# A block's three products in two PSUM banks of their own, in the first two layers of a graph network kernel

## The chip, the cores and the metric

One NeuronCore of a Trainium2 chip runs the whole program. The metric is device time in microseconds (us) for one execution; the kernel before was run three times, with a median of 4966.76 us. One further execution was recorded by the hardware profiler, and every row in this document comes from that one. PE is TensorE's matmul stream and PEld its weight loads, ACT is ScalarE, DVE is VectorE, POOL is GpSimd, SP is SyncE (it issues DMAs here).

## What is computed

Four message-passing layers over one graph of 6250 nodes and 206250 edges with 128 features per node. The first three are a relational graph network with 8 edge types, the fourth has 5 types and a gate.

```python
def _rgcn_layer(h, W, src, dst, rel, norm, activation):
    t = jnp.einsum('nd,rdo->rno', h, W)
    msg = t[rel, src] * norm
    agg = jax.ops.segment_sum(msg, dst, num_segments=N_NODES)
    return agg if activation is None else activation(agg)

h = _rgcn_layer(x, W_in, src, dst, edge_type_8, norm, relu)
h = _rgcn_layer(h, W_hid, src, dst, edge_type_8, norm, relu)
h = _rgcn_layer(h, W_out, src, dst, edge_type_8, norm, None)
x = layernorm(x + h)
x = layernorm(x + gated_layer(x, ..., edge_type_5))
```

## The kernel before, in words

The nodes are cut into 64 blocks of 98 (BS, NB). A first stage of about 1000 us sorts the edges into tables, and beside it computes, for each block, the products that the first layer needs. The code calls this pass layer -1. Then come the layers 0, 1, 2 and 3.

Each layer runs over 17 batches of edges (BATCHES), each batch in 16 steps u (STEPS). Most messages are summed per source node first and the weights are applied to the sum; edges that find no slot there ("spills") take a row of a table in DRAM that holds h times every weight matrix, 98 x 1024 numbers per block. POOL fetches such rows by indirect DMA (L682). So the table of a layer has to be written before POOL can begin on that layer. It is written block by block out of the layer before it.

In the step u of layer 0 or 1, PE does in this order (`body`, L1664): a gather for a step five ahead (`gather`, matmuls L1617, banks 0 and 2 by turns), `sum_spills` (L1661, bank 6), `sum_tiles` (L1638, bank 4), every fourth step `apply_weights` (L1648, bank 5), and then one stage of finishing a block of nodes (`fin_end`, L1479). There are four stages to a block, one in each of four steps:

- stage 0, `turn_block` (L1448): the block's sums, which ACT has just passed through Relu into `h_t` (`relu_block`, L767), are transposed into `turn`, 128 columns of bank 7 (L1471). ACT copies them to `h_even` or `h_odd`, from where the next layer gathers (`turned_block`, L786).
- stages 1 to 3, `multiply` (L1432) with c = 0, 1, 2: the block times 384, 384 and 256 columns of the weights of the next layer (L1441, two matmuls each in the trace), into `product`, the other 384 columns of the same bank 7. ACT copies each to `rows_out` (`keep_rows`, L807); after the third it issues the DMA that writes the block's rows of the table (L812).

ACT's order in a step is: copy a gather (L916), in stage 0 `relu_block`, copy the tile sums (L924), and then in stage 0 `turned_block` and in the others `keep_rows`.

Since all of this goes through one bank, PE waits before each write. Before the transpose: for `h_ready` (the Relu), for `rows_kept` (all products so far are copied) and for `h_saved` (the previous block's transpose is copied). Before a product: for `rows_kept` up to the chunk just ahead of it, and for c = 0 also for `h_saved` of this block's own transpose.

During the batches i >= 2 of a layer, four blocks are finished in each batch, so that 60 of 64 are done when the last batch ends. The last four blocks (60 to 63) come after it (`hybrid_layer`, L1683, L943): there the four stages of each block follow each other with nothing between them, and ACT does relu, copy of the transpose, three copies of products and the DMA for each block in turn. Below, this stretch is called the tail of a layer. The next layer's first gather that needs the last blocks, and POOL's first indirect DMA, come behind it. SP loads the next weights into `wbuf` at the beginning of the tail (L466).

The layers 2 and 3 finish their blocks differently (`fin_norm`, with a normalisation); layer 2 computes its products in bank 7 too.

Of the kernel before, what the change touches and what calls it, by code (L numbers as in the profile page):

```python
# [8 lines left out]
ACT = mybir.ActivationFunctionType  # L9
# [12 lines left out]
BS, NB = 98, 64  # L22
# [41 lines left out]
def gnn_program(nc, x, src, dst, type5, type8, edge_w, w_in, w_hid, w_out, w_gated, gate_w, gate_b, bias, out):  # L64
# [9 lines left out]
    with ExitStack() as ctx:  # L74
        def sb(name, shape, dt=f32, of=ctx):
            return of.enter_context(nc.sbuf_tensor(name, shape, dt))

        def sem(name):
            return ctx.enter_context(nc.semaphore(name))
# [15 lines left out]
        wbuf = [sb(f"wbuf{i}", [P, R0 * D]) for i in range(2)]  # L95
        rows_out = [sb(f"rows_out{i}", [P, R0 * D]) for i in range(2)]
        h_t = [sb(f"h_t{i}", [P, BS]) for i in range(2)]
# [84 lines left out]
        banks = ctx.enter_context(nc.psum_tensor("banks", [P, 8, 512], f32))  # L182
# [5 lines left out]
        product, turn = last_bank[:, 0:384], last_bank[:, 384:512]  # L188
# [72 lines left out]
        h_saved = sem("h_saved")  # L261
# [6 lines left out]
        rows_kept = sem("rows_kept")  # L268
# [69 lines left out]
        def adds_before(layer, i, u):  # L338
            if isinstance(i, int) and i == 0:
                here = max(u // 4 * 8 - 8 + min(u % 4, 2) * 4, 0) + (max(u - 2, 0) + 1) // 2  # L340
            else:
                here = i * ADDS + (u // 4 * 8 + min(u % 4, 2) * 4 + (u + 1) // 2 - CARRIED)
            return here + layer * BATCHES * ADDS

        def block_number(layer, b):
            return b + (layer + 1) * NB

        def chunk_number(layer, b, c):
            return b * 3 + ((layer + 1) * 3 * NB + c) if layer < 2 else b * 2 + (9 * NB + c)
# [11 lines left out]
        def nodes(b):  # L361
            return bass.ds(b * BS, BS)

        def wait(engine, semaphore, count):
            if not isinstance(count, int) or count > 0:
                engine.wait_ge(semaphore, count)  # L366
# [363 lines left out]
        def _(act):  # L730
# [58 lines left out]
            def keep_rows(layer, blk, c):  # L789
                b, half, j = blk  # L790
                buf, n = j % 2, chunk_number(layer, b, c)
                act.wait_ge(multiplied, n + 1)
                if c == 0:
                    wait(act, rows_stored[buf], half * 16 + (layer + 1) * (16 * NB // 2))
                if layer == 2:
                    if c == 0:
                        nc.scalar.activation(gates[buf][:, :], product[0:BS, 256:256 + R1], ACT.Sigmoid).then_inc(gates_ready, 1)
                        act.wait_ge(gates_ready, b + 1)
                        nc.scalar.activation(h_odd[:, bass.ds(b, 1), D:D + R1].rearrange("p o r -> p (o r)"),
                                             gates[buf][:, :], ACT.Copy).then_inc(gates_saved, 1)  # L800
                    for r in ((3, 4), (0, 1, 2))[c]:
                        last = nc.scalar.activation(rows_out[buf][0:BS, r * D:(r + 1) * D],
                                                    product[0:BS, r % 3 * D:(r % 3 + 1) * D], ACT.Copy,
                                                    scale=gates[buf][:, r:r + 1])
                else:
                    first, end = CHUNKS[c]
                    last = nc.scalar.activation(rows_out[buf][0:BS, first:end], product[0:BS, 0:end - first], ACT.Copy)  # L807
                last.then_inc(rows_kept, 1)
                if c == (1 if layer == 2 else 2):
                    cols = R1 * D if layer == 2 else R0 * D  # L810
                    act.wait_ge(rows_kept, n + 1)
                    act.dma_start(table_rows[(layer + 1) % 2][nodes(b), 0:cols], rows_out[buf][0:BS, 0:cols]  # L812
                                  ).then_inc(rows_stored[buf], 16)
# [27 lines left out]
            def fin_begin(layer, blk, old, stage, own):  # L841

                if layer < 2:
                    if stage == 0:
                        relu_block(layer, blk, own)
                    return
                if stage == 0 and layer == 2 and old:
                    keep_rows(layer, old, 0)
                if stage == 2:
                    root_block(layer, blk)  # L850
                if stage == 3:
                    norm_block(layer, blk)
                    if layer == 2:
                        turned_norm(layer, blk)
# [74 lines left out]
            def body(layer, i, half, par, fin, first=False):  # L929
                for u in range(STEPS):  # L930
                    j, stage = u // 4, u % 4
                    blk, own = quad_block(i - 2, j), adds_before(layer, i, 0 if j == 0 else 4)
                    old = None if first and j == 0 else block_before(i - 2, j)
                    rows = kept(layer, i, half, par, u)
                    if rows:
                        keep_gather(*rows)
                    if fin:
                        fin_begin(layer, blk, old, stage, own)
                    keep_sums(layer, i, u)
                    if fin:  # L940
                        fin_end(layer, blk, old, stage, own)
# [45 lines left out]
        def _(dve):  # L987
# [303 lines left out]
            def add_before(layer, i, u, starts):  # L1291

                if u >= 2:
                    k = u // 2 - 1
                    start = starts[4 if u % 4 == 0 else 8] if starts else first_nodes(i, 0, 1)[0]
                    add_spill(layer, i, k, adds_before(layer, i, u), start)
                elif not (isinstance(i, int) and i == 0):
                    add_spill(layer, i - 1, SB - 1, adds_before(layer, i, u), starts[4])
# [132 lines left out]
        def _(pe):  # L1431
            def multiply(layer, blk, c):  # L1432
                b, half, j = blk
                n = chunk_number(layer, b, c)
                pe.wait_ge(h_ready, block_number(layer, b) + 1)
                wait(pe, rows_kept, n)
                if c == 0 and 0 <= layer < 2:
                    pe.wait_ge(h_saved, b + (layer * NB + 2))
                first, end = (GATED_CHUNKS if layer == 2 else CHUNKS)[c]
                logits = layer == 2 and c == 0  # L1440
                last = nc.tensor.matmul(product[0:BS, 0:end - first], h_t[j % 2][:, :], wbuf[(layer + 1) % 2][:, first:end],  # L1441
                                        start=True, stop=not logits)
                if logits:
                    last = nc.tensor.matmul(product[0:BS, 256:256 + R1], ident[0:BS, 0:BS], gate_b_all[0:BS, :],
                                            start=False, stop=True)
                last.then_inc(multiplied, 1)

            def turn_block(layer, blk):  # L1448
                b, half, j = blk
                buf, m = j % 2, block_number(layer, b)  # L1450
                if layer < 2:
                    wait(pe, rows_kept, chunk_number(layer, b, 0))
                if layer == 2:
                    pe.wait_ge(rows_kept, chunk_number(layer, b, 0) - 1)
                if layer < 0:
                    pe.wait_ge(x_loaded[buf], half * 16 + 16)
                    wait(pe, h_ready, m)
                    nc.tensor.transpose(turn[:, 0:BS], res[buf][:, :], ident[0:BS, 0:BS]).then_inc(turned, 1)
                    return
                if layer == 2:  # L1460
                    pe.wait_ge(agg_ready, b + 1)
                    pe.wait_ge(h_ready, m)
                    pe.wait_ge(h_saved, 2 * NB + 1)
                    nc.tensor.transpose(turn[0:BS, :], h_t[buf][:, :], ident[:, :]).then_inc(turned, 1)
                    return
                pe.wait_ge(h_ready, m + 1)
                if layer < 2:
                    pe.wait_ge(h_saved, b + (layer * NB + 1))
                else:
                    wait(pe, y_ready, b + (layer - 2) * NB)  # L1470
                nc.tensor.transpose(turn[0:BS, :], h_t[buf][:, :], ident[:, :]).then_inc(turned, 1)  # L1471
# [295 lines left out]
```

## Time and profile before

| what | value |
|---|---|
| median of 3 runs | 4966.76 us (4964.65 to 4969.6) |
| the profiled execution, its own time | 4959.46 us |
| its span, first to last instruction | 4957.7 us |
| PE matmul busy | 4155.7 us, 84% of the span |
| ACT busy | 2311.1 us, 47% |
| DVE busy | 3181.4 us, 64% |
| POOL busy | 2849.7 us, 57% |
| mean granted TensorE clock | 0.903 |

The granted clock is a share of full speed: 1.00 is 2.4 GHz and 0.50 is 1.2 GHz. A line of the timeline gives the start, the duration, the engine, the line of the kernel, the operation, its output and inputs, how many instructions are merged, and in brackets how long the engine had been idle and what ended that idle time. A line of the groups gives busy time in us and the mean ns of one, and after the second bar the idle time just ahead of these instructions.

### The profile page before, as it was taken

How to read it: one execution, taken by the hardware profiler on the slowest of the kernel's cores; microseconds unless marked ns; L12 is line 12 of the kernel's file. 1: busy time of each engine (PE TensorE's matmuls, PEld its weight loads, DVE VectorE, ACT ScalarE, POOL GpSimd, SP SyncE). 2: the span in 40 equal slices, each digit the busy share in tenths (PEclk: the TensorE clock that was granted, in tenths of full speed). 3: DMA queues.
4: the chain of work that ended last, by engine and by line, in shares of the span. 5: the costliest groups of instructions: out<-in, count | busy, mean ns of one | idle time of the engine just before them, and what ended most of it. 6: DMA issues, size and time to landing. Idle time of an engine off the chain costs nothing. (4 is left out here: it accounts for less than half of the span.)

```text
span 4957.7 us, 117843 instructions
## 1 busy us (share of the span) xinstructions
PE 4155.7 (84%) x32743; PEld 3664.7 (74%) x32743; DVE 3181.4 (64%) x8555; ACT 2311.1 (47%) x7472; POOL 2849.7 (57%) x2761
## 2 busy tenths in 40 slices
PE   3565555599999998899999989988888878889987
PEld 2333333389889896898988968888888868888886
DVE  7999999855555553555555535655556646666764
ACT  1112111155555554455555544766667644444442
POOL 0000000067777774777777747766667647777775
PEclk7666676699999998999999989999999979999997
DMA  2111111188888886888888868877778858888885
GB/s 60 41 41 45 40 37 40 32 262 264 268 264 264 262 270 181 239 269 264 264 256 261 271 182 238 247 232 233 234 232 244 231 157 244 243 239 244 248 243 132
DMA packets 698815, 993.90 MB, mean 200 GB/s; under 512 B 137689, under 2 KB 463608, under 8 KB 698136
## 3 DMA queue, kind: packets, MB, share of 16 engines
q1 hardware_dynamic: 568056, 707.96, 44.6%
q0 software_dynamic: 87104, 178.43, 16.3%
q10 hardware_dynamic: 42976, 99.56, 5.9%
q8 instruction: 291, 4.77, 0.4%
q14 instruction: 388, 3.18, 0.2%
HBM read 596.92 MB, written 385.44 MB: 198 GB/s over the span
## 5 line engine op out<-in xcount | busy, mean ns | idle before, releaser
L682 POOL DMA_INDIRECT gathered<-table,rows_now x2720 | 2819.1, 1036 | 1269.0 <-issue 935.2
L1638 PE MATMUL banks<-code_hot,tiles 128*128 128x128 f32 x8704 | 1233.4, 286 | 18.7 <-DMA tiles<-fetched_rows 14.5
L1638 PEld LDWEIGHTS banks<-code_hot,tiles 128*128 128x128 f32 x8704 | 1081.5, 195 | 21.9 <-DMA tiles<-fetched_rows 15.6
L916 ACT ACTIVATE g_out<-banks,scales 128x128 f32<-128x128 f32 x3264 | 930.7, 375 | 190.8 <-ACT rows_out L807 69.6
L924 ACT ACTIVATE acc_sb<-banks 128x256 f32<-128x256 f32 x1088 | 417.8, 384 | 1288.2 <-PE banks L1638 1273.6
L1661 PE MATMUL banks<-spill_hot,gathered 128*128 128x64 f32 x5440 | 770.4, 270 | 78.9 <-DMA gathered<-table,rows_now 74.9
L1661 PEld LDWEIGHTS banks<-spill_hot,gathered 128*128 128x128 f32 x5440 | 727.9, 196 | 116.6 <-DMA gathered<-table,rows_now 88.2
L1289 DVE TENSOR_TENSOR sums<-sums,banks 128x16 f32 x2176 | 371.3, 171 | 685.6 <-PE banks L1648 459.7
L1230 DVE TENSOR_TENSOR code_hot<-iota,codes 128x512 f32<-128x512 f32 x1088 | 746.5, 686 | 2.2 <-PE banks L1638 1.3
L1441 PE MATMUL banks<-wbuf,h_t 128*98 128x384 f32 (+2 forms) x1408 | 618.2, 525 | 40.9 <-ACT rows_out L807 26.2
L1648 PE MATMUL banks<-acc_sb,wbuf 128*128 128x128 f32 x3944 | 531.6, 289 | 142.8 <-ACT acc_sb L924 83.2
L1648 PEld LDWEIGHTS banks<-acc_sb,wbuf 128*128 128x128 f32 x3944 | 479.2, 198 | 221.7 <-issue 121.8
L1617 PE MATMUL banks<-h_odd,src_hot 98*128 98x128 f32 (+1 forms) x4352 | 609.3, 285 | 2.8 <-ACT g_out L916 1.8
L1617 PEld LDWEIGHTS banks<-h_odd,src_hot 98*128 98x128 f32 x4352 | 571.1, 199 | 40.1 <-issue 24.2
L1617 PE MATMUL banks<-h_even,src_hot 98*128 98x128 f32 x4352 | 589.5, 280 | 13.1 <-DVE src_hot L1220 9.3
L1617 PEld LDWEIGHTS banks<-h_even,src_hot 98*128 98x128 f32 x4352 | 552.8, 196 | 50.3 <-issue 23.2
L1220 DVE TENSOR_SCALAR src_hot<-src_line,part_f 98x512 f32<-98x512 bf16 x1088 | 534.1, 491 | 66.5 <-PE banks L1617 60.8
L807 ACT ACTIVATE rows_out<-banks 98x384 f32<-98x384 f32 (+1 forms) x576 | 262.4, 455 | 532.6 <-PE banks L1441 527.0
L1282 DVE TENSOR_TENSOR sums<-sums,banks 128x64 f32 x544 | 120.5, 222 | 601.7 <-PE banks L1661 394.7
L663 POOL CAST rowf<-raw_i 96x512 f32<-96x512 int32 x17 | 24.5, 1438 | 788.1 <-DMA raw_w<-in_edge_weight 786.7
L916 ACT ACTIVATE g_out<-banks,slot_gate 128x128 f32<-128x128 f32 x1088 | 309.9, 371 | 62.6 <-DVE slot_gate L1267 52.8
L1441 PEld LDWEIGHTS banks<-wbuf,h_t 128*98 128x98 f32 x1408 | 215.6, 186 | 85.4 <-issue 43.7
(162 smaller groups left out, 3182.5 us busy)
## 6 DMA issues: line engine op xcount, KB each, us to landing
fetched_rows<-g_out SPq DMA_DIRECT2D x1088, 256.0 KB
tiles<-fetched_rows SPq DMA_DIRECT2D x1088, 256.0 KB
src_line<-cell_src SPq DMA_DIRECT2D x272, 392.0 KB
table<-rows_out ACTq DMA_DIRECT2D x192, 392.0 KB
gathered<-table,rows_now POOLq DMA_INDIRECT x2720
table<-rows_out ACTq DMA_DIRECT2D x64, 245.0 KB
res<-in_x SPq DMA_DIRECT2D x126, 49.0 KB
h_odd<-hrow ACTq DMA_DIRECT2D x64, 49.0 KB
```

The lines of the kernel that those rows point to most:

```text
L682: nc.gpsimd.indirect_dma_start(gathered[:, s, :], None, tables[layer % 2][0:NPAD * R0, :], bass.IndirectOffsetOnAxis(ap=rows_now[now][:, k ...
L807: last = nc.scalar.activation(rows_out[buf][0:BS, first:end], product[0:BS, 0:end - first], ACT.Copy)
L916: last = nc.scalar.activation(g_out[u % 4][:, k, :], fetch_ps(layer, u, k)[:, 0:D], ACT.Copy, scale=scale)
L924: nc.scalar.activation(acc_sb[u // 4 % 2][:, :, u % 4 * 2:u % 4 * 2 + 2, :].rearrange("p r g w -> p g r w"), acc[:, 0:2 * CODES].rearrange ...
L1220: nc.vector.tensor_scalar(src_hot[u % 2][:, :], src_line[u // 4][:, u % 4, :], part_f[0:BS, 0:1], None, ALU.is_equal).then_inc(src_hot_rea ...
L1230: nc.vector.tensor_tensor(code_hot[u % 2][:, :, :], iota1[:, :].unsqueeze(1).to_broadcast([P, 4, CODES]), codes[par][:, 4 * u:4 * u + 4].u ...
L1289: nc.vector.tensor_tensor(at, at, w_ps[:, g % 8 * WIN:(g % 8 + 1) * WIN], ALU.add).then_inc(added, 1)
L1441: last = nc.tensor.matmul(product[0:BS, 0:end - first], h_t[j % 2][:, :], wbuf[(layer + 1) % 2][:, first:end], start=True, stop=not logits)
L1617: last = nc.tensor.matmul(fetch_ps(layer, u, k), src_hot[u % 2][:, k * P:(k + 1) * P], h_rows[layer % 2][:, 4 * u + k, 0:D + R1 if layer = ...
L1638: last = nc.tensor.matmul(acc[:, at:at + CODES], tiles[:, u % TILES, a, :], code_hot[u % 2][:, a, :], start=(a % 2 == 0), stop=(a % 2 == 1))
L1648: last = nc.tensor.matmul(w_ps[:, 0:P], w[:, r * D:(r + 1) * D], acc_sb[o % 2][:, r, :, :], start=(r == 0), stop=(r == rels - 1))
L1661: nc.tensor.matmul(window[:, 0:SWIN], gathered[:, a % RING, :], spill_hot[k % 2][:, q, :], start=(q == 0), stop=(q == PT - 1)).then_inc(sp ...
```

## The change

In layers 0 and 1 the products no longer go to bank 7. Chunk 0 goes to bank 1, chunk 1 to bank 3 and chunk 2 to bank 1 again; `turn` stays alone in bank 7. The waits are adapted. The transpose no longer waits for `rows_kept`. The product c = 0 no longer waits for its block's `h_saved`, and waits until all earlier chunks are copied, as it did. The product c = 1 waits only for the previous block's chunk 1, which was the last user of bank 3; c = 2 waits only for this block's chunk 0. The order of instructions on every engine stays as it was, and so do their number and sizes, the DMAs among them. Layers -1, 2 and 3 are untouched.

```diff
+        def product_of(layer, c):
+
+            return banks[:, (1, 3, 1)[c], 0:384] if layer in (0, 1) else product
+
...
                     first, end = CHUNKS[c]
-                    last = nc.scalar.activation(rows_out[buf][0:BS, first:end], product[0:BS, 0:end - first], ACT.Copy)
+                    last = nc.scalar.activation(rows_out[buf][0:BS, first:end], product_of(layer, c)[0:BS, 0:end - first],
+                                                ACT.Copy)
...
                 pe.wait_ge(h_ready, block_number(layer, b) + 1)
-                wait(pe, rows_kept, n)
-                if c == 0 and 0 <= layer < 2:
-                    pe.wait_ge(h_saved, b + (layer * NB + 2))
+                if layer in (0, 1):
+                    pe.wait_ge(rows_kept, (n, n - 2, n - 1)[c])
+                else:
+                    wait(pe, rows_kept, n)
...
-                last = nc.tensor.matmul(product[0:BS, 0:end - first], h_t[j % 2][:, :], wbuf[(layer + 1) % 2][:, first:end],
+                last = nc.tensor.matmul(product_of(layer, c)[0:BS, 0:end - first], h_t[j % 2][:, :], wbuf[(layer + 1) % 2][:, first:end],
...
-                if layer < 2:
+                if layer < 0:
                     wait(pe, rows_kept, chunk_number(layer, b, 0))
```

## Rows read from the trace of the kernel before

**Rows 1.** The page, busy time of each engine over the span.
```profile
PE 4155.7 (84%) x32743; PEld 3664.7 (74%) x32743; DVE 3181.4 (64%) x8555; ACT 2311.1 (47%) x7472; POOL 2849.7 (57%) x2761
```

**Rows 2.** Groups by line and shape, layer 0's batches, 1115 to 1915 us.
```profile
L1638 PE MATMUL banks<-code_hot,tiles 128*128 128x128 f32 x1880 | 260.8, 282 | 0.0
L1617 PE MATMUL banks<-h_even,src_hot 98*128 98x128 f32 x1775 | 235.6, 276 | 0.0
L1441 PE MATMUL banks<-wbuf,h_t 128*98 128x384 f32 x232 | 93.8, 486 | 0.0
```

**Rows 3.** Groups by line, layer 1's batches, 2090 to 2895 us.
```profile
L1441 PE MATMUL banks<-wbuf,h_t 128*98 128x384 f32 x348 | 129.0, 452 | 0.0
```

**Rows 4.** Timeline, tail of layer 0: one whole block (61) and the next one's begin.
```profile
1953.79 0.28 ACT L767 ACTIVATE h_t<-sums 128x98 f32<-128x98 f32 x1 [0.48 <-ACT rows_out L807]
...
1954.18 0.42 PE L1471 MATMUL banks<-ident,h_t 128*98 128x128 f32 x1 [1.29 <-ACT rows_out L807]
1954.63 0.28 ACT L786 ACTIVATE h_odd<-banks 98x128 f32<-98x128 f32 x1 [0.56 <-PE banks L1471]
...
1955.06 1.57 PE L1441 MATMUL banks<-wbuf,h_t 128*98 128x384 f32 x2 [0.46 <-ACT h_odd L786]
1956.67 0.49 ACT L807 ACTIVATE rows_out<-banks 98x384 f32<-98x384 f32 x1 [1.75 <-PE banks L1441]
...
1957.30 1.57 PE L1441 MATMUL banks<-wbuf,h_t 128*98 128x384 f32 x2 [0.67 <-ACT rows_out L807]
1958.91 0.49 ACT L807 ACTIVATE rows_out<-banks 98x384 f32<-98x384 f32 x1 [1.75 <-PE banks L1441]
...
1959.54 1.14 PE L1441 MATMUL banks<-wbuf,h_t 128*98 128x256 f32 x2 [0.67 <-ACT rows_out L807]
1960.72 0.38 ACT L807 ACTIVATE rows_out<-banks 98x256 f32<-98x256 f32 x1 [1.32 <-PE banks L1441]
...
1961.58 0.28 ACT L767 ACTIVATE h_t<-sums 128x98 f32<-128x98 f32 x1 [0.48 <-ACT rows_out L807]
```

**Rows 5.** Timeline: each tail's first Relu and last product copy, and POOL's next start.
```profile
1946.13 0.29 ACT L767 ACTIVATE h_t<-sums 128x98 f32<-128x98 f32 x1 [3.16 <-DVE sums L1289]
...
1976.30 0.38 ACT L807 ACTIVATE rows_out<-banks 98x256 f32<-98x256 f32 x1 [1.32 <-PE banks L1441]
...
1980.44 0.95 POOL L682 DMA_INDIRECT gathered<-table,rows_now  x1 [56.47 <-DMA table<-rows_out]
...
2923.88 0.28 ACT L767 ACTIVATE h_t<-sums 128x98 f32<-128x98 f32 x1 [2.98 <-DVE sums L1289]
...
2953.20 0.38 ACT L807 ACTIVATE rows_out<-banks 98x256 f32<-98x256 f32 x1 [1.32 <-PE banks L1441]
```

**Rows 6.** Stretches: us, busy time of each engine (instructions), granted clock, DMA share, GB/s.
```profile
1943.70:1946.40 2.70, 0.00 (x0) 0.00 (x0) 1.39 (x8) 0.27 (x1) 0.00 (x0) 1.00 0.76 229
1953.80:1961.60 7.80, 4.70 (x7) 1.37 (x7) 0.21 (x1) 1.94 (x6) 0.00 (x0) 0.50 0.16 51
1976.70:1981.00 4.30, 4.30 (x22) 4.30 (x21) 0.97 (x2) 2.29 (x8) 0.56 (x1) 0.50 0.46 154
1982.00:1988.00 6.00, 4.21 (x33) 3.68 (x31) 4.09 (x8) 3.74 (x15) 4.78 (x5) 1.00 0.78 210
```

**Rows 7.** Line L1441 from 1915 to 1980 us: ns min/median/max of one matmul.
```profile
L1441 PE MATMUL banks<-wbuf,h_t x36: 379/715/932, 1918.8 to 1975.6; 128*98 128x384 f32 x24, 128*98 128x256 f32 x12
```

**Rows 8.** Timeline, PE at a granted clock of 1.00: transpose, gather, and two products.
```profile
1371.61 0.27 PE L1471 MATMUL banks<-ident,h_t 128*98 128x128 f32 x1
...
1371.72 1.06 PE L1617 MATMUL banks<-h_even,src_hot 98*128 98x128 f32 x8
...
1918.79 0.81 PE L1441 MATMUL banks<-wbuf,h_t 128*98 128x384 f32 x2
...
1940.31 0.59 PE L1441 MATMUL banks<-wbuf,h_t 128*98 128x256 f32 x2
```

**Rows 9.** The load of the next weights: its issue, and its size with us to landing.
```profile
1943.61 0.37 SPq L466 DMA_DIRECT2D wbuf<-in_L_gnn_W_out  x1
...
wbuf<-in_L_gnn_W_out SPq DMA_DIRECT2D x1, 512.0 KB, 4.0
```

## The prediction

> **What bounds the kernel now.** I read the page first: PE is busy for 84% of the span and no other engine for more than 64% [rows 1]. Then I looked at the products alone, because they are all that the change touches, by stage. While the batches of layer 0 run, PE never stands idle ahead of a product: 0.0 us over 232 matmuls of 384 columns [rows 2], and 0.0 over all 348 in layer 1 [rows 3]. A step's gather and tile sums lie between two products, so ACT has copied the one long before PE comes to the next. The waits that the change removes are therefore over before they are asked for, in the batches.
>
> The tails are different. In one block of a tail [rows 4] PE and ACT take turns and never overlap: transpose, copy, product, copy, product, copy, product, copy, next Relu. From Relu to Relu it is 1961.58 - 1953.79 = 7.79 us. The tail of layer 0 lasts from 1946.13 to 1976.30 + 0.38, which is 30.55 us; that of layer 1 from 2923.88 to 2953.20 + 0.38, 29.70 us [rows 5]. Nothing hides this: POOL stood idle for 56.47 us until the last rows of the table had landed, and began the next layer 1980.44 - 1976.68 = 3.76 us after the last copy [rows 5]. So what a tail loses, the next layer's start gains.
>
> PE is at half clock in there. It had no matmul from 1943.70 to 1946.40, and then a granted clock of 0.50, 1.2 GHz, with 4.70 us of matmul in a block of 7.80 [rows 6]. It ran at 0.50 on through a stretch in which it was busy all of the time, 4.30 of 4.30 us, and at 1.00 in the stretch behind that [rows 6].
>
> **The change, part by part.**
>
> *Batches, layers 0 and 1: nothing.* No instruction is added or moved and no DMA; SP's and POOL's queues are the same. Cover: the step's other matmuls. If that cover were gone, a product would wait at most for its predecessor's copy, as in a tail.
>
> *Transpose without the wait for `rows_kept`: nothing.* It still needs this block's Relu, which stands behind the previous block's last copy in ACT's queue [rows 4].
>
> *Tails: products no longer wait for the copy just ahead.* I lay out one block, from Relu start as 0, with durations of rows 4. The transpose starts at 0.39 (1954.18 - 1953.79). ACT copies it while PE goes on.
>
> At 1.2 GHz: at full clock the matmul behind a transpose starts 0.11 us after it [rows 8]; doubled, 0.22, so product 0 starts at 0.61 and ends at 2.18 (1.57). Copy 0 runs 2.22 to 2.71. One matmul of the pair takes 0.93 [rows 7], so the two start 1.57 - 0.93 = 0.64 apart. Product 1 follows without a wait, at 0.61 + 1.28 = 1.89, and ends at 3.46; copy 1 runs 3.50 to 3.99. Product 2 needs copy 0 (2.71, and 0.14 from there to PE's start, as 1957.16 to 1957.30) and a free PE (3.17): 3.17 to 4.31. Copy 2 runs 4.35 to 4.73. The next Relu comes 0.48 later, for the DMA's issue in between: 5.21. A block saves 7.79 - 5.21 = 2.58.
>
> At 2.4 GHz: the pair takes 0.81, its halves start 0.81 - 0.49 = 0.32 apart, the short product takes 0.59 [rows 2, 8]. Product 0 is 0.50 to 1.31, copy 0 1.35 to 1.84, product 1 1.14 to 1.95, copy 1 1.99 to 2.48, product 2 1.98 to 2.57, copy 2 2.61 to 2.99, next Relu 3.47.
>
> A tail is three blocks and a fourth up to its last copy. All at 1.2 GHz: 3 x 5.21 + 4.73 = 20.36, which gains 10.19 and 9.34, together 19.5. All at 2.4 GHz: 3 x 3.47 + 2.99 = 13.40, which gains 17.15 and 16.30, together 33.4. The clock that the new tail gets is in no row. PE would now stream from 0.39 to 4.31 of 5.21 us at 1.2 GHz, without a gap, where it had a gap behind each product; that lies between the old block (0.50 throughout) and the unbroken stretch behind which 1.00 came back, and is near to neither. So I take the middle, 26.5, as some blocks at each level, and keep both ends.
>
> A rule of the Trainium skill speaks against this: "TensorE: Matmul & The Clock Gate", in its section on a second failure mode of the gate ("psum-queue depth-cycling"), says that going round PSUM banks left PE with small pauses, and the clock swinging between its two levels. By it the clock would not hold the higher level, and the sum would be nearer to 19.5. No row here shows banks taken by turns in a tail.
>
> *What is late next.* In a block, ACT: its copies 1 and 2, the DMA's issue and the next Relu. Behind the tail: POOL's start, still the landing of the last rows; a block's DMA lands in less than the 3.76 us above, about the shortest block, so they don't queue up. The next weights are issued at 1943.61 and land 4.0 us later [rows 9], some 12 us ahead of even the shortest tail's end.
>
> *A price that no row shows* is PE writing to banks 1 and 3 in these layers. The gathers' bank pair 0 and 2 and bank 4 take 276 and 282 ns for the same 128 columns [rows 2], so I take none; the bounds are none, and what the slower rival names.
>
> **The sum.** The profiled execution took 4959.46 us (its span 4957.70 and 1.76 around it); less 26.5 it is 4932.96. It lies 7.3 under the median of the runs, so I make the forecast against the median: 4966.76 - 26.5 = 4940.3.
>
> **The rivals.**
>
> *Low clock throughout.* Both tails stay at 1.2 GHz: 4966.76 - 19.5 = 4947.3. For it: 0.50 in every later block of the old tail. Against: PE is busy for 3.9 of 5.2 us now, not 4.7 of 7.8. The rule on bank cycling that was cited above from the Trainium skill would make it so.
>
> *High clock throughout.* The clock doesn't fall at all or returns at once: 4966.76 - 33.4 = 4933.4. Against: in layer 0 it falls after an idle stretch ahead of the tail, which the change leaves as it is.
>
> *The gain is hidden.* The next layer's start waits for something else, and the time stays at 4966.8, within 0.2%. Against: POOL's releaser is the table's DMA [rows 5], and the weights are early [rows 9].
>
> *Slower: writes to banks 1 and 3 cost more.* Place: the products in the batches, 348 in each of two layers, 696 matmuls on a PE that has no slack there. Price: from 0.052 us more on each (696 x 0.052 = 36.4, less 26.5, is 9.9 or 0.2%) it decides; at 0.1 us more the time is 4966.8 + 69.6 - 26.5 = 5009.9. Against: the like durations in banks 0, 2 and 4 [rows 2].
>
> *The change does not do what it says*, if the waits let PE run no further ahead than before: the time of the hidden case, and counted there. The counts in the diff allow product 1 as soon as product 0 is issued, so I give it little.
>
> **How the numbers follow.** Forecast with a mixed clock 0.58, low clock 0.18, high clock 0.14, hidden 0.07, slower 0.03. What a measurement of this kernel can tell from no change is about 0.2%, or 9.9 us. The first three are all faster by more: faster 0.90, same 0.07, slower 0.03. The range runs from the high-clock case less 3 us, for the spread of the runs shown (4964.65 to 4969.6), to the low-clock case and 5 us, for that spread and for some of the gain lost on the way: 4930 to 4952.
>
> **What would show each step.** In the changed profile: L1441's idle time in the batches still 0.0. In the tails, the third product pair starting behind copy 0, two pairs back to back before it, and Relu to Relu between 3.5 and 5.2 us instead of 7.79. The granted clock of the tails says which of the three clock cases it was. POOL's idle time before the next layer's first DMA falls by 10 to 17 us, twice. The forecast is wrong if that idle time falls and the next tail comes no earlier, if a product in the batches takes over 486 ns, or if Relu to Relu stays over 6 us.

## The result and the profile after

The changed kernel takes 4937.94 us in the median of 5 runs (4930.92 to 4946.8); the kernel before takes 4966.76 in the median of 5 runs on the same chip (4964.5 to 4969.6). The ratio is 0.9941 with a 95% interval of 0.9930 to 0.9952: 28.8 us less. Two later sets of runs of the changed kernel, on other occasions, gave 0.9945 (0.9928 to 0.9962) and 0.9942 (0.9928 to 0.9957).

Busy times barely moved. This is the first part of the page of the changed kernel, against [rows 1]:

```profile
PE 4134.2 (84%) x32743; PEld 3653.5 (74%) x32743; DVE 3180.4 (64%) x8555; ACT 2311.0 (47%) x7472; POOL 2841.7 (58%) x2761
```

The kernel does the same work; PE's 21.5 us less come with a mean granted clock of 0.910 instead of 0.903. In the batches nothing changed either. These are the products there (layer 0 from 1115 to 1925 us by line and shape, then layer 1 from 2080 to 2895 us by line, all shapes together; L1447 is the line that was L1441), against [rows 2, 3]. The last line is from the kernel before: layer 1 from 2090 to 2895 us by line and shape.

```profile
L1447 PE MATMUL banks<-wbuf,h_t 128*98 128x384 f32 x234 | 95.3, 489 | 0.0
...
L1447 PE MATMUL banks<-wbuf,h_t 128*98 128x384 f32 x353 | 131.2, 453 | 0.0
...
L1441 PE MATMUL banks<-wbuf,h_t 128*98 128x384 f32 x232 | 94.5, 489 | 0.0
```

There is no idle time ahead of a product before, and none after. In layer 0 a matmul of 384 columns takes 489 ns into banks 1 and 3, against 486 into bank 7; but in layer 1 of the kernel before it took 489 into bank 7 too, so 3 ns are no price of the banks.

The tails are where the time went. The timeline of the tail of layer 0, against [rows 4]: some lines of block 61, and those of block 62.

```profile
1957.96 0.28 ACT L771 ACTIVATE h_t<-sums 128x98 f32<-128x98 f32 x1 [0.48 <-ACT rows_out L811]
...
1958.54 3.33 PE L1447 MATMUL banks<-wbuf,h_t 128*98 128x384 f32 x6
...
1962.78 0.29 ACT L771 ACTIVATE h_t<-sums 128x98 f32<-128x98 f32 x1 [0.48 <-ACT rows_out L811]
...
1963.12 0.32 PE L1477 MATMUL banks<-ident,h_t 128*98 128x128 f32 x1 [1.24 <-ACT h_t L771]
...
1963.27 2.12 PE L1447 MATMUL banks<-wbuf,h_t 128*98 128x384 f32 x6
1963.47 0.28 ACT L790 ACTIVATE h_odd<-banks 98x128 f32<-98x128 f32 x1 [0.41 <-PE banks L1477]
...
1964.11 0.49 ACT L811 ACTIVATE rows_out<-banks 98x384 f32<-98x384 f32 x1 [0.37 <-PE banks L1447]
...
1964.72 0.25 PEld L1447 LDWEIGHTS banks<-wbuf,h_t 128*98 128x98 f32 x2 [0.64 <-issue]
1964.76 0.49 ACT L811 ACTIVATE rows_out<-banks 98x384 f32<-98x384 f32 x1 [0.15 <-PE banks L1447]
1965.43 0.38 ACT L811 ACTIVATE rows_out<-banks 98x256 f32<-98x256 f32 x1 [0.18 <-PE banks L1447]
...
1966.29 0.29 ACT L771 ACTIVATE h_t<-sums 128x98 f32<-128x98 f32 x1 [0.48 <-ACT rows_out L811]
```

All six matmuls of a block's three products now stand in one unbroken group behind the transpose, where there were three groups of two with 0.46 to 0.67 us of idle time ahead of each. ACT waits for a product 0.37, 0.15 and 0.18 us instead of 1.75, 1.75 and 1.32. PE's wait ahead of the transpose is still there, 1.24 us where it was 1.29. The order of work is the same; the waits ahead of the products went, and in block 62 the matmuls also run at the higher clock. From Relu to Relu it is 4.82 us for block 61 and 3.51 for block 62, where it was 7.79.

The idle time ahead of the products from 1915 to 1990 us, which holds the last of them in the batches and the whole tail, was 7.2 us and is 0.1 (before, then after):

```profile
L1441 PE MATMUL banks<-wbuf,h_t 128*98 128x384 f32 (+1 forms) x36 | 21.7, 700 | 7.2 <-ACT rows_out L807 5.4 <-ACT h_odd L786 1.8
...
L1447 PE MATMUL banks<-wbuf,h_t 128*98 128x384 f32 (+1 forms) x38 | 16.7, 559 | 0.1
```

The ends of both tails, against [rows 5]; the last line is from the kernel before, POOL's first DMA behind the tail of layer 1:

```profile
1953.54 0.28 ACT L771 ACTIVATE h_t<-sums 128x98 f32<-128x98 f32 x1 [3.16 <-DVE sums L1294]
...
1968.95 0.38 ACT L811 ACTIVATE rows_out<-banks 98x256 f32<-98x256 f32 x1 [0.18 <-PE banks L1447]
...
1973.09 0.94 POOL L686 DMA_INDIRECT gathered<-table,rows_now  x1 [44.59 <-DMA table<-rows_out]
...
2912.64 0.28 ACT L771 ACTIVATE h_t<-sums 128x98 f32<-128x98 f32 x1 [2.98 <-DVE sums L1294]
...
2928.05 0.38 ACT L811 ACTIVATE rows_out<-banks 98x256 f32<-98x256 f32 x1 [0.18 <-PE banks L1447]
...
2932.49 0.94 POOL L686 DMA_INDIRECT gathered<-table,rows_now  x1 [43.64 <-DMA table<-rows_out]
...
2957.34 0.94 POOL L682 DMA_INDIRECT gathered<-table,rows_now  x1 [58.62 <-DMA table<-rows_out]
```

Both tails take 15.79 us, from 30.55 and 29.70: 14.76 and 13.91 us less, 28.67 together. POOL starts 3.76 and 4.06 us after the last copy, where before it was 3.76 both times, and still waits for the table's DMA: nothing else took over, and the next layer starts earlier by what the tail lost, but for the 0.30 us in layer 1.

The profiled execution itself took 4935.65 us, 23.8 less than the profiled one of before, and not 28.67: from layer 0's first Relu to the tail's first Relu it took 829.9 us (1123.65 to 1953.54), where that of before took 823.1 (1123.06 to 1946.13). The experiments tell whether that belongs to the change.

The clock, in stretches of the changed kernel, against [rows 6] (us, busy time of PE, PEld, DVE, ACT, POOL with instructions, granted clock, DMA share, GB/s): the stretch without a matmul ahead of the tail, then the blocks 60, 61 and 62, and block 63 up to the tail's last copy.

```profile
1951.10:1953.50 2.40, 0.00 (x0) 0.00 (x0) 1.38 (x8) 0.00 (x0) 0.00 (x0) 1.00 0.77 228
1953.54:1957.96 4.42, 3.18 (x7) 1.30 (x7) 0.21 (x1) 1.93 (x6) 0.00 (x0) 0.62 0.18 55
1957.96:1962.78 4.82, 3.58 (x7) 1.62 (x7) 0.21 (x1) 1.93 (x6) 0.00 (x0) 0.64 0.26 83
1962.78:1966.29 3.51, 2.25 (x7) 0.90 (x7) 0.21 (x1) 1.93 (x5) 0.00 (x0) 1.00 0.36 114
1966.29:1969.33 3.04, 2.67 (x13) 1.67 (x14) 1.60 (x4) 1.93 (x5) 0.00 (x0) 1.00 0.42 132
```

It falls in block 60, as it did before; but it is back during block 61, and stays at 1.00, 2.4 GHz, until the tail is over. Before, it stayed at 0.50 to the tail's end.

### The profile page after: what moved, and what is told of

It reads as the page before. It is cut to its first block, busy times and chain, and to the rows that moved or that the text cites. A ratio compares the mean times of both kernels' runs of the same rounds, so it can differ in the third digit from the quotient of the medians.

```text
span 4933.7 us, 117683 instructions
## 1 busy us (share of the span) xinstructions
PE 4134.2 (84%) x32743; PEld 3653.5 (74%) x32743; DVE 3180.4 (64%) x8555; ACT 2311.0 (47%) x7472; POOL 2841.7 (58%) x2761
## 4 chain that ended last, share of the span: by engine, by line
PE 55%; POOL 10%; DVE 10%; issue 10%; ACT 6%; DMA 5%; ACTq 1%; DVEq 1%; SPq 0%; POOLq 0%
PE banks L1644 14%; PE banks L1623 14%; POOL gathered L686 10%; PE banks L1654 8%; PE banks L1667 8%; PE banks L1447 8%; DMA gathered<-table,rows_now 3%; DVE prod L1056 2%; DVE spill_key L1102 2%; ACT g_out L921 1%; PE banks L1566 1%; PE banks L1535 1%; DVE ko L1047 1%; ACT rows_out L806 1%; DVE cell_rhs L1071 1%
## 5 line engine op out<-in xcount | busy, mean ns | idle before, releaser
L1447 PE MATMUL banks<-wbuf,h_t 128*98 128x384 f32 (+2 forms) x1408 | 607.0, 518 | 27.4 <-ACT rows_out L811 16.2
L1447 PEld LDWEIGHTS banks<-wbuf,h_t 128*98 128x98 f32 x1408 | 215.3, 184 | 60.8 <-issue 19.1
```

Source lines behind the costliest of these rows:

```text
L1447: last = nc.tensor.matmul(product_of(layer, c)[0:BS, 0:end - first], h_t[j % 2][:, :], wbuf[(layer + 1) % 2][:, first:end], start=True, st ...
```

## The experiments

The theory: the waits between a product and the copy ahead of it, in the eight blocks of the two tails, are the whole of the gain; the clock multiplies it; nothing happens in the batches and nothing is given back in the next layer. Rivals: the banks themselves, a gain that the next layer gives back, or one single wait that holds everything. Each kernel below ran beside the kernel before on the same chip.

### Banks without the waits

```diff
-                if layer in (0, 1):
-                    pe.wait_ge(rows_kept, (n, n - 2, n - 1)[c])
-                else:
-                    wait(pe, rows_kept, n)
+                wait(pe, rows_kept, n)
+                if c == 0 and 0 <= layer < 2:
+                    pe.wait_ge(h_saved, b + (layer * NB + 2))
...
-                if layer < 0:
+                if layer < 2:
                     wait(pe, rows_kept, chunk_number(layer, b, 0))
```

> The products go to banks 1, 3, 1 in layers 0 and 1, and every wait stays as in the kernel before. Theory (the gain is the waits that fall away in the two tails): time as before, 4966.8 within 0.2%, Relu to Relu in a tail 7.8 us, POOL idle before layers 1 and 2 56 to 59 us. Rival (the banks themselves matter): a gain or a loss with the waits unchanged; if half of the 28.8 us came from the banks, 4952. Second rival (the batches of layers 0 and 1 run differently with other banks): first Relu to the tail's first Relu away from 823 and 829 us by more than the 7 us by which two executions already differ.

Measured: ratio 1.0000 (0.9989 to 1.0012). Tails of 29.84 and 29.83 us. One block of the tail, as a stretch:

```profile
1968.44:1976.24 7.80, 4.70 (x7) 1.37 (x7) 0.21 (x1) 1.94 (x6) 0.00 (x0) 0.50 0.16 51
```

It is the block of before to the digit [rows 6]. So the banks are worth nothing by themselves, and cost nothing, to within 6 us. The second rival's sign did appear: layer 0 took 832.5 us from its first Relu to the tail's (1121.17 to 1953.71), over 7 us more than the 823.1 of before. But this stretch varies without the change too. It took 827.9 in the kernel before with idle products ahead of its tails (below), whose batches are untouched, and 823.9 in the next kernel, which has the change in layer 0; over all thirteen profiles it lies between 823.1 and 832.5. The same stretches of both layers together are 1652.0 and 1661.7 us in the two profiles with the old batches, and 1650.9 to 1656.9 in the ten with the new banks in both layers. So the 6.8 us of the first profile are no price of the change.

### Layer 0 alone

```diff
-            return banks[:, (1, 3, 1)[c], 0:384] if layer in (0, 1) else product
+            return banks[:, (1, 3, 1)[c], 0:384] if layer == 0 else product
...
-                if layer in (0, 1):
+                if layer == 0:
                     pe.wait_ge(rows_kept, (n, n - 2, n - 1)[c])
                 else:
                     wait(pe, rows_kept, n)
+                if c == 0 and layer == 1:
+                    pe.wait_ge(h_saved, b + (layer * NB + 2))
...
-                if layer < 0:
+                if layer < 2 and layer != 0:
                     wait(pe, rows_kept, chunk_number(layer, b, 0))
```

> The change in layer 0 alone; layer 1 has the bank and the waits of the kernel before. Theory (each tail gains by itself, and nothing is given back): the tail of layer 0 takes 13.4 to 20.4 us (15.8 in the changed kernel), that of layer 1 29.7, and the time is half-way, 4966.8 - 14.4 = 4952. Rival (the first tail's gain is lost in the next layer, or only one of them counts): 4938 or 4967.

Measured: ratio 0.9967 (0.9954 to 0.9980), 16.4 us less than 4964.34. The two tails as stretches:

```profile
1952.19:1967.06 14.87, 10.73 (x34) 4.90 (x35) 2.23 (x7) 7.72 (x20) 0.00 (x0) 0.89 0.32 100
2911.69:2942.36 30.67, 19.22 (x31) 6.45 (x32) 2.23 (x7) 7.71 (x20) 0.00 (x0) 0.51 0.14 42
```

Half of the change gives half of the gain, and a shorter first tail is not paid back in the layer behind it: from the last copy of the first tail to the second tail's first Relu it took 944.6 us (1967.06 to 2911.69), and 947.2 in the kernel before.

### Which waits: two half-way kernels

First only product 0 is let go ahead of the transpose's copy, and each product still waits for the one just ahead:

```diff
-                if layer in (0, 1):
-                    pe.wait_ge(rows_kept, (n, n - 2, n - 1)[c])
-                else:
-                    wait(pe, rows_kept, n)
+                wait(pe, rows_kept, n)
```

> Banks as in the change, and the waits for the transpose's copy fall away, but each product still waits until the product just ahead is copied. Theory (the gain is mostly products running ahead of copies): only the copy of the transpose comes off the path. At 1.2 GHz, by the durations before: product 0 starts 0.61 after Relu's start instead of 1.27, so Relu to Relu is 7.79 - 0.66 = 7.1, the two tails gain 5 us, 4962. If the clock came back to 2.4 GHz in the tail, 4.9 us a block and 4943. Rival (the wait for the transpose's copy is what held the tail): most of the 28.8 us, about 4940, at Relu to Relu near 4.

Measured: ratio 0.9983 (0.9973 to 0.9994), 8.4 us less. Timeline of one block in the tail of layer 0:

```profile
1955.75 0.28 ACT L771 ACTIVATE h_t<-sums 128x98 f32<-128x98 f32 x1 [0.48 <-ACT rows_out L811]
...
1956.33 1.49 PE L1444 MATMUL banks<-wbuf,h_t 128*98 128x384 f32 x2
...
1958.49 1.57 PE L1444 MATMUL banks<-wbuf,h_t 128*98 128x384 f32 x2 [0.67 <-ACT rows_out L811]
...
1962.78 0.28 ACT L771 ACTIVATE h_t<-sums 128x98 f32<-128x98 f32 x1 [0.48 <-ACT rows_out L811]
```

7.03 us from Relu to Relu (7.1 expected), with 0.67 us of idle time left ahead of each later product. The clock falls in the first block of each tail (0.52 in layer 0; 0.71 in layer 1, where that block takes 5.80) and is at 0.50 in all blocks behind it. Then the other way round: products 1 and 2 run ahead, and product 0 waits again for the transpose's copy.

```diff
                 else:
                     wait(pe, rows_kept, n)
+                if c == 0 and 0 <= layer < 2:
+                    pe.wait_ge(h_saved, b + (layer * NB + 2))
```

> The change, with one wait put back: product 0 waits until the block's transpose is copied. Theory: products 1 and 2 still run ahead, so at 1.2 GHz product 0 runs 1.27 to 2.84 after Relu's start, product 1 2.55 to 4.12, product 2 3.83 to 4.97, next Relu 5.87: 1.9 us a block saved, 15 us in the two tails, 4952; at 2.4 GHz 4.1 a block and 4938. Rival (the wait put back is the main one): 4962 or more.

Measured: ratio 0.9957 (0.9943 to 0.9971), 21.3 us less. A block whose products ran partly at each level:

```profile
1964.30 0.29 ACT L771 ACTIVATE h_t<-sums 128x98 f32<-128x98 f32 x1 [0.48 <-ACT rows_out L811]
...
1965.42 2.77 PE L1449 MATMUL banks<-wbuf,h_t 128*98 128x384 f32 x6 [0.46 <-ACT h_odd L790]
...
1969.09 0.29 ACT L771 ACTIVATE h_t<-sums 128x98 f32<-128x98 f32 x1 [0.48 <-ACT rows_out L811]
```

And a block of layer 1's tail at 0.50 throughout, as a stretch:

```profile
2932.28:2938.13 5.85, 4.15 (x7) 1.67 (x7) 0.21 (x1) 1.93 (x6) 0.00 (x0) 0.50 0.22 69
```

One gap of 0.46 us is left, and a block takes 4.2 to 5.9 us, with the clock at 0.69 and 0.66 over the two tails. So most of the gain is products running ahead of copies, and the transpose's wait is the smaller part. At 1.2 GHz the two add up: a block saves 7.79 - 7.03 = 0.76 us with the one and 7.79 - 5.85 = 1.94 with the other, 2.70 together, where the prediction's layout gave 2.58 for the whole change. In time they add up too, 8.4 and 21.3 against 28.8. By their tails they fall short of it, 6.2 and 19.9 us against 28.7 in the first profile of the change and more in the others. What is missing goes with the clock: in both tails of the change it came back to 1.00 and stayed there, while with one gap of 0.46 us left it went up and down between blocks (1.00, 0.67, 0.50 and 0.57 in layer 1), and with two of 0.67 it stayed at 0.50.

### The clock

Four idle products on PE ahead of each tail, into bank 1, which product 0 overwrites. They add to the work, and nobody reads them.

```diff
                 apply_weights(layer, BATCHES - 1, 3, adds_before(layer, BATCHES - 1, 14))
+                if layer < 2:
+                    pe.wait_ge(rows_kept, chunk_number(layer, NB - 4, 0))
+                    for a in range(4):
+                        nc.tensor.matmul(banks[:, 1, 0:384], ident[:, :], wbuf[(layer + 1) % 2][:, 0:384],
+                                         start=True, stop=True)
```

> The change, and four idle products more on PE ahead of each tail (384 columns into bank 1, overwritten later, nobody reads them), so that PE has work in the 2.9 us in which it had none before the first Relu. Theory (the low clock in the tail's first two blocks follows from that idle stretch): granted clock 1.00 through both tails, all blocks at 3.5 us, tail 13.4 us instead of 15.8, 2 x 2.4 us less than the changed kernel, 4933. Rival (the clock falls in the tail because of the tail's own gaps): the clock falls later in the tail, time as the changed kernel, 4938. Rival (the idle work delays the first transpose): the tail's first Relu to transpose grows over 0.4 us and the time is above 4938.

Measured: ratio 0.9925 (0.9908 to 0.9942). Both tails at full clock, as stretches; a tail's first block takes 3.52 us like the others, so the idle products do not delay it:

```profile
1946.39:1959.98 13.59, 9.45 (x35) 4.36 (x35) 2.23 (x7) 7.70 (x20) 0.00 (x0) 1.00 0.34 107
2907.16:2920.76 13.60, 9.64 (x35) 4.38 (x35) 2.23 (x7) 7.71 (x20) 0.00 (x0) 1.00 0.32 94
```

The same edit in the kernel before:

> The kernel before, with the same four idle products ahead of each tail. Theory (the old tail's gaps behind each product keep the clock low by themselves): the first block at 2.4 GHz, then 0.50 as before; at most one block's 2.2 us gained in each tail, 4962 to 4967. Rival (the idle stretch alone made the clock fall, and half of the change's gain is clock): all blocks at 2.4 GHz, 5.6 us from Relu to Relu, 8.8 us a tail, 4949.

Measured: ratio 0.9996 (0.9986 to 1.0005). The first three blocks of the tail of layer 0:

```profile
1953.94:1959.67 5.73, 2.67 (x8) 0.87 (x7) 0.21 (x1) 1.93 (x5) 0.00 (x0) 1.00 0.16 50
1959.67:1967.33 7.66, 4.57 (x7) 1.33 (x7) 0.21 (x1) 1.93 (x6) 0.00 (x0) 0.55 0.17 52
1967.33:1975.12 7.79, 4.71 (x7) 1.38 (x7) 0.21 (x1) 1.93 (x5) 0.00 (x0) 0.50 0.16 52
```

The clock was at 1.00 through the first block, and fell in the second, although PE had had work until the tail began (busy for all of the 3.10 us ahead of the first Relu). So in the old tail it falls without any idle stretch ahead of it, behind a block with gaps of 0.46, 0.67 and 0.67 us ahead of its products and 1.29 ahead of the next transpose, while in the new tail, with its single gap of 1.24 us to a block, no block at 1.00 throughout was followed by a slower one.

Is it the idle products that hold the clock in the new tail? Both kernels were run again.

> The changed kernel again, for a second profile and more runs. Theory (the tails' gain depends on when the clock comes back in them): the tails between 13.4 and 20.4 us, the time 4930 to 4947, and the runs spread more widely than those before. Rival (the batches' difference of 7 us in layer 0 belongs to the change): the batches of layer 0 again 830 us from first Relu to the tail's first Relu, not 823.

> The change with the idle products ahead of each tail, again, for a second profile. Theory (with work on PE ahead of the first Relu the clock does not fall): both tails 13.6 us again, at a granted clock of 1.00. Rival (the clock falls or not by chance, as it did not fall in one of the changed kernel's two profiles): a tail with a block of over 4 us.

> The changed kernel a third time. Theory (without idle products the clock may fall at the tail's first blocks or not, from execution to execution): tails of 13.6 to 15.8 us, and at least one of them over 14. Rival (the clock always holds, and the first profile was the exception): both 13.6.

Measured: in the second profile of the changed kernel the clock did not fall at all, though PE had no work in the stretch ahead of the tail; in the third it fell in one tail of two. As stretches, second profile (the idle stretch, blocks 61 to 63 of layer 0, all of layer 1's tail):

```profile
1945.40:1947.90 2.50, 0.01 (x1) 0.00 (x0) 1.36 (x8) 0.00 (x0) 0.00 (x0) 1.00 0.75 215
...
1951.48:1961.54 10.06, 7.17 (x27) 3.46 (x28) 2.02 (x6) 5.78 (x15) 0.00 (x0) 1.00 0.38 120
2902.98:2916.57 13.59, 9.43 (x34) 4.37 (x35) 2.22 (x7) 7.71 (x20) 0.00 (x0) 1.00 0.33 95
```

and the first block of layer 1's tail in the third:

```profile
2906.88:2911.61 4.73, 3.50 (x7) 1.62 (x7) 0.21 (x1) 1.92 (x5) 0.00 (x0) 0.65 0.13 17
```

Over three profiles the changed kernel's six tails are 15.79, 15.79, 13.58, 13.59, 13.59 and 14.80 us, 14.5 in the mean. The tail of layer 0 in "Layer 0 alone", which has the same code, took 14.87, with block 60 at 0.64: four of seven fell. The four with idle products, two from each of its profiles, are 13.58 to 13.60. Four of four at 1.00 against three of seven agrees with the idle products holding the clock, but does not settle it, and in the times it can't be seen: 0.9925 and 0.9936 (0.9921 to 0.9951) with them, 0.9941 to 0.9945 without. The rest of the second set's expectation did not hold: the runs of the changed kernel spread over 23.4 us, but those of the kernel before over 24.2 beside it. And the sign of its rival came: in the second profile layer 0's batches again took 829.8 us. The third has 825.5, and the two layers' batches together, above, show no price.

### A version that beats both

With the products no longer waiting, ACT's order bounds the tail: copy 2, the DMA's issue, the Relu, and then PE's transpose and product 0. PE's 1.24 us ahead of each transpose are spent on that. So the next block's Relu is moved ahead of the copy of product 1, and the two banks go on by turns from block to block, with the idle products kept.

```diff
-            return banks[:, (1, 3, 1)[c], 0:384] if layer in (0, 1) else product
+            return banks[:, (1, 3)[(c + j) % 2], 0:384] if layer in (0, 1) else product
...
-                    pe.wait_ge(rows_kept, (n, n - 2, n - 1)[c])
+                    pe.wait_ge(rows_kept, n - 1)
...
-                        fin_begin(layer, blk, old, stage, own)
+                        if layer >= 2 or j == 0:
+                            fin_begin(layer, blk, old, stage, own)
                         fin_end(layer, blk, old, stage, own)
+                        if layer < 2 and stage == 1 and j < 3:
+                            fin_begin(layer, quad_block(STEPS - 1, j + 1), blk, 0, own)
```

> The idle products ahead of the tail; the two banks by turns over all products, also from one block to the next; and in the tails ACT makes the next block's Relu ahead of the copy of product 1. Theory (in the new tail ACT's order is the bound: copy 1, copy 2, DMA issue, next Relu, transpose, product 0): the Relu and the transpose come off the path, a block takes ACT's own work, about 2.6 us instead of 3.5, the tail about 11 us, and the time is 4 x 2.4 = some 9 to 10 us under the changed kernel, 4928. Rival (the DMA of the table's rows, one in every 2.6 us, becomes the bound): the tail shrinks but POOL starts later than 3.8 us after the last copy, and the time stays near 4933.

Measured: 4921.33 us, ratio 0.9908 (0.9893 to 0.9922), the lowest median of all. Timeline in the tail of layer 0 (L1480 is the transpose, L1450 the products), and both tails as stretches:

```profile
1950.25 0.49 ACT L811 ACTIVATE rows_out<-banks 98x384 f32<-98x384 f32 x1 [0.37 <-PE banks L1450]
1950.64 0.28 ACT L771 ACTIVATE h_t<-sums 128x98 f32<-128x98 f32 x1
1950.90 0.49 ACT L811 ACTIVATE rows_out<-banks 98x384 f32<-98x384 f32 x1
1951.37 0.27 PE L1480 MATMUL banks<-ident,h_t 128*98 128x128 f32 x1
1951.53 2.27 PE L1450 MATMUL banks<-wbuf,h_t 128*98 128x384 f32 x6
...
1955.65 0.65 PE L1450 MATMUL banks<-wbuf,h_t 128*98 128x256 f32 x2 [0.42 <-ACT rows_out L811]
```

```profile
1948.91:1959.00 10.09, 8.99 (x35) 4.37 (x35) 2.23 (x7) 6.89 (x20) 0.00 (x0) 1.00 0.46 143
2908.06:2918.55 10.49, 9.16 (x35) 4.36 (x35) 2.22 (x7) 6.82 (x20) 0.00 (x0) 1.00 0.43 125
```

In the first five lines ACT no longer waits ahead of the Relu or of copy 1, and PE goes from one block's products to the next transpose without a gap. Not every wait is gone: in the third block product 2 waits 0.42 us for copy 0 again. The tails are a little shorter than the 11 us expected. POOL starts 3.75 and 3.77 us after the last copy, so the table's DMA did not become the bound. The same without the idle products:

> The same as the best version so far without the idle products: two banks by turns over all products and the next block's Relu ahead of the copy of product 1 in the tails. Theory (the Relu's place in ACT's order is worth about 0.9 us a block at 2.4 GHz, whatever the clock does ahead of the tail): tails of 10 to 13 us, the low end where the clock stays at 1.00, time some 5 us over the version with idle products and some 10 under the changed kernel, 4926 to 4932. Rival (the idle products brought most of it): tails as in the changed kernel, 13.6 to 15.8.

```profile
1960.23:1970.31 10.08, 8.96 (x34) 4.37 (x35) 2.23 (x7) 6.89 (x20) 0.00 (x0) 1.00 0.47 145
```

Measured: ratio 0.9914 (0.9896 to 0.9931), tails of 10.08 and 10.50 us, both at 1.00. POOL starts 3.76 and 4.49 us after the last copy; 4.49 was also seen once in the changed kernel. So the Relu's place and the banks by turns, which were not run apart, brought the shorter tails, and these show nothing of the idle products. In time the intervals of the two versions overlap, and this one's just touches that of the changed kernel.

### All together

Gain of the tails in the profile against 30.55 + 29.70 us, and gain in time, as one less the ratio, times the median of the runs of before:

| kernel | tails, us | gain of the tails | gain in time (95%) |
|---|---|---|---|
| banks without waits | 29.84 + 29.83 | 0.6 | 0 (-6 to 5) |
| before, idle products | 28.49 + 28.62 | 3.1 | 2 (-2 to 7) |
| only product 0 freed | 27.62 + 26.39 | 6.2 | 8 (3 to 13) |
| layer 0 alone | 14.87 + 30.67 | 14.7 | 16 (10 to 23) |
| product 0 waits | 20.04 + 20.32 | 19.9 | 21 (14 to 28) |
| the change, first profile | 15.79 + 15.79 | 28.7 | 29 (24 to 35) |
| the change, second profile | 13.58 + 13.59 | 33.1 | 27 (19 to 36) |
| the change, third profile | 13.59 + 14.80 | 31.9 | 29 (21 to 36) |
| the change, idle products | 13.59 + 13.60 | 33.1 | 37 (29 to 46) |
| the change, idle products, again | 13.60 + 13.58 | 33.1 | 32 (24 to 39) |
| Relu early, two banks by turns, idle products | 10.09 + 10.49 | 39.7 | 46 (39 to 53) |
| Relu early, two banks by turns, no idle products | 10.08 + 10.50 | 39.7 | 43 (34 to 52) |

The tails' gain lies within every interval. So nothing beside the tails is needed to explain the times; the intervals are 9 to 18 us wide, and a few us elsewhere would not show in them. The other tails with the old waits and no idle products took 29.83 to 30.67 us, so the two taken for reference may be off by about 1 us together.

## Why the prediction was right

- **Where the change counts.** Batches nothing, tails all: the products' idle time stayed at 0.0 in the batches, layer 0 alone gave half, and the banks alone nothing.
- **The layout of a block.** At 2.4 GHz 3.47 us were worked out and 3.51 measured, a tail of 13.40 against 13.58 to 13.60. Product 2 waited for copy 0, as laid out: its weight load starts at 1964.72, 0.12 us after that copy's end, and PE's group of six goes on without a gap. At 1.2 GHz no block of the changed kernel ran at one level alone; with the same durations 7.1 was expected of the kernel that frees product 0 only, and 7.03 measured, and 5.87 of the one in which product 0 waits, and 5.85 measured.
- **The clock.** The term that was a choice: the middle between both ends, 26.5 us. The six tails of the changed kernel are 14.5 us in the mean, so by the tails the gain is 31.2; the measured one is 28.8. The clock came back sooner than the middle, in block 61 at the latest, and in three tails of six it didn't fall. So the mixed case is what came, but the closeness of the number, 4940.3 against 4937.9, is partly luck: no row stood for the middle, and by the tails the high-clock case, 33.4, was nearer than 26.5. The reason that the prediction gave against that case, the idle stretch ahead of the tail, failed: with that stretch the clock held in three tails of six, and in the kernel before it fell without one. If both tails had stayed at 1.2 GHz, the layout gives 19.5 us; of the 28.7 in the first profile about a third is then the clock, an estimate.
- **The rule against it.** With three products on two banks the clock recovered or held in all six tails, and with all products on one bank, or on two with the old waits, it stayed at 0.50 once it had fallen. The runs side with the gaps and not with the banks: one group of six matmuls without a wait, against three groups of two. The Trainium skill ("TensorE: Matmul & The Clock Gate", the section on "psum-queue depth-cycling") tells of another kernel in which small pauses of PE come with the cycling, and lays the swinging clock to them. Here the banks by turns took the pauses away, so the prediction's use of it, the clock not holding the higher level, did not come; the kernel in which one pause of 0.46 us a block is left did swing, which agrees with it.
- **The end of the tail.** POOL's releaser stayed the table's DMA, 3.76 to 4.49 us behind the last copy in the three profiles; in the first its idle time fell by 11.9 and 15.0 us, as forecast (10 to 17). The hidden-gain rival fell with that.
- **The slower rival.** 489 against 486 ns a matmul, where it needed 52 ns more to decide (696 x 0.052 is 36.2, not the 36.4 of the prediction; nothing hangs on it). The sign of being wrong that the prediction set, over 486 ns, was met by its letter; it was set too tight, since the kernel before takes 489 in layer 1. The rival fell; the kernel with the banks alone shows it in the time.
- **The profiled execution** was forecast at 4932.96 and took 4935.65; the 6.8 us that layer 0's batches took longer are no part of the change, since the two layers' batches together took no longer with it than without.

## What to carry to other kernels

Look for the stage in which two engines hand one buffer back and forth with nothing else to do: here a second bank, with the waits loosened, was worth nothing where other work lies between, and half of the stage's time, clock and all, where none does. Read the idle time of the instruction by stage and not over the span: here it was 0.0 in 800 us of a layer's batches and 7.2 us in the 30 us of its tail. When one wait is gone, ask at once what is late next; here it was a Relu behind the last copies in ACT's order, and moving it, with the banks by turns, took the two tails from 27.2 us together at full clock to 20.6.

## What was not expected of the hardware

In the kernel before with idle products ahead of the tail, gaps of 0.46 and 0.67 us ahead of the products went with a clock that was at 1.00 in the first block (PE busy 2.67 of 5.73 us), at 0.55 in the second and at 0.50 in the third, in the tail of layer 0. In the changed kernel a block at 1.00 has PE busy for 2.25 of 3.51 us, in one piece, and no such block was followed by one at 0.50. Where product 0 waits, with 0.46 us left ahead of the products beside the 1.24 ahead of the transpose, a block at 1.00 (PE busy 2.46 of 4.19 us) was followed by one at 0.67. And with the same kernel and the same 2.5 us without a matmul ahead of the tail, the clock fell in three tails and held in three. What decides that stays open.
